# Reordered opening of an eight-core attention and channel-mix layer: Wk stored piece by piece, fewer PE transposes, an earlier lead of the normalisation

## The diff under test

- `NPE` goes from 20 to 12: groups 12 to 19 are turned by DMA too. A pair is turned in the queue's step of its second group, right behind the store of that group, where it was turned one step later.
- Wk lies in DRAM as eight contiguous pieces, in the order in which they are loaded.
- In the opening VectorE casts piece 7 and makes the key feature of group 2 before it takes the statistics of group 4; blocks 4 and 5 of M wait for a key feature only, and not also for block 2 and 3 being moved out.
- The statistics run up to 9, 11 and 13 groups in steps 4, 5 and 6 (before: 8, 9 and 10), and 7 ahead up to step 13; before, 7 ahead was reached in step 14.
- The queue on SyncE issues the store of a group before the next load of `x`; GpSimd sums key features, and issues its loads, three groups later at first, then two, one and none.

```diff
--- before.py
+++ after.py
@@ -48,14 +48,14 @@
     LAST = (4, 8)
     G0 = CH[0][1]
     NM = 16 * len(CH)
-    NPE = 20
+    NPE = 12
 
     nc = bass.Bass("TRN2", target_bir_lowering=False)
 
     x_h = nc.dram_tensor("x", [S, T, C], F32, kind="ExternalInput").ap()
 
 
-    w_h = {nm: nc.dram_tensor(nm, [2, 128, NCH, 512] if nm == "wk" else [128, NCH, C],
+    w_h = {nm: nc.dram_tensor(nm, [NCH, 128, 2, 512] if nm == "wk" else [128, NCH, C],
                               F32, kind="ExternalInput").ap() for nm in WNAMES}
     bo_h = nc.dram_tensor("bo", [128, C], F32, kind="ExternalInput").ap()
     mu_h = nc.dram_tensor("mu", [128, 2 * NCH], F32, kind="ExternalInput").ap()
@@ -198,7 +198,7 @@
 
     def summed(gg):
 
-        return min(gg + (4 if gg < 8 else 5 if gg < 11 else 6 if gg < 14 else 7 if gg < 17 else 8), NGG)
+        return min(gg + (4 if gg < 4 else 5 if gg < 5 else 6 if gg < 6 else 7 if gg < 14 else 8), NGG)
 
     def applied(gg):
 
@@ -251,10 +251,10 @@
             mb, h, j = 16 * n + b, b // 8, b % 8
             g0, size = CH[n]
             pe.wait_ge(sem["dv_kf"], job(g0 + size - 1, h) + 1)
-            if mb >= 2:
-                pe.wait_ge(*m_done(mb - 2))
             if 4 <= mb < 6:
                 pe.wait_ge(sem["dv_kf"], mb + 3)
+            elif mb >= 2:
+                pe.wait_ge(*m_done(mb - 2))
             for gg in range(g0, g0 + size):
                 m = pe.matmul(PS[m_bank(mb)][:, :], xn_tm[xslot(gg)][:, j * 128:(j + 1) * 128],
                               kf_tm[gg % 16][:, HS[h]], start=(gg == g0),
@@ -580,10 +580,10 @@
         w_cast(5)
         k_feature(1, 0)
         w_cast(6)
+        k_feature(2, 0)
+        w_cast(7)
         sums(4)
         moments(4)
-        w_cast(7)
-        k_feature(2, 0)
         k_feature(3, 0)
         apply(4)
         sums(5, (0,))
@@ -865,7 +865,7 @@
 
         for gg in range(NGG):
             s, g = gg // NG, gg % NG
-            gp.wait_ge(sem["dv_kf"], job(gg, 1) + 1)
+            gp.wait_ge(sem["dv_kf"], job(gg + (3 if gg < 32 else 2 if gg < 40 else 1 if gg < 48 else 0), 1) + 1)
             if g == 0:
                 if s > 0:
                     gp.wait_ge(sem["gp_ksb"], s)
@@ -933,7 +933,7 @@
         def load_w(i):
             cs = slice(2 * (i % 4), 2 * (i % 4) + 2)
             sp.dma_start(wst[i // 4][:, cs, :],
-                         w_h["wk"][i // 4, :, cs, :]).then_inc(sem["d_w%d" % i], 16)
+                         w_h["wk"][i]).then_inc(sem["d_w%d" % i], 16)
 
         def load_p2w(nm):
             sp.dma_start(WT[nm].rearrange("p c n -> p (c n)"),
@@ -955,12 +955,11 @@
         sp.dma_start(mu, mu_h).then_inc(sem["d_mu"], 16)
         for gg in range(NGG):
             sp.wait_ge(sem["dv_xn"], gg + 1)
+            store_xn(gg)
             if 6 <= gg + 4 < NGG:
                 load_x(gg + 4)
-            store_xn(gg)
-            if gg > NPE and gg % 2 == 0:
-                turn_pair(gg - 2)
-        turn_pair(NGG - 2)
+            if gg > NPE and gg % 2 == 1:
+                turn_pair(gg - 1)
 
         sp.wait_ge(sem["d_ws"], 16 * NCH * len(P2W))
         load_p2w("wq")
@@ -1056,11 +1055,11 @@
     def blocks(a):
         return np.ascontiguousarray(w(a).reshape(C, C // 128, 128).transpose(2, 1, 0))
 
-    def halves(a):
-        b = blocks(a)
-        return np.ascontiguousarray(b.reshape(128, C // 128, 2, C // 2).transpose(2, 0, 1, 3))
-
-    ws = {"wq": blocks(L0_attn_wq), "wk": halves(L0_attn_wk), "wv": blocks(L0_attn_wv),
+    def eighths(a):
+        b = blocks(a).reshape(128, C // 256, 2, 2, C // 2)
+        return np.ascontiguousarray(b.transpose(3, 1, 0, 2, 4).reshape(C // 128, 128, 2, C // 2))
+
+    ws = {"wq": blocks(L0_attn_wq), "wk": eighths(L0_attn_wk), "wv": blocks(L0_attn_wv),
           "wo": blocks(L0_attn_wo), "wr": blocks(L0_ffn_W_r), "wkf": blocks(L0_ffn_W_k),
           "wvf": blocks(L0_ffn_W_v)}
     bo = np.ascontiguousarray(np.broadcast_to(w(L0_attn_bo).reshape(1, C), (128, C)))
```

## The computation

```python
xn = layernorm(x)                                   # [16, 4096, 1024] float32
q, k, v = heads(xn @ wq.T), heads(xn @ wk.T), heads(xn @ wv.T)   # 16 heads
qf, kf = elu(q) + 1, elu(k) + 1
kv = einsum("bhsd,bhse->bhde", kf, v)
attn = einsum("bhsd,bhde->bhse", qf, kv) / (sum(qf * sum_s(kf)) + eps)
# channel mix: xr, xk are mixtures of xn with the token before it
ffn = sigmoid(xr @ W_r) * (square(relu(xk @ W_k)) @ W_v)
y = x + attn @ wo.T + bo + ffn
```

## Baseline

| what | value |
|---|---|
| median of 3 runs | 1610.06 us (1608.71 to 1835.8) |
| the profiled execution's own time | 1608.67 us |
| its span (slowest core) | 1607.1 us |
| TensorE (PE) busy | 1593.9 us (99%) |
| VectorE (DVE) / ScalarE (ACT) / GpSimd (POOL) busy | 1093.9 / 694.2 / 316.4 us |
| chain that ended last | PE 97%, DMA 2% |
| 30 to 45 us: PE busy, granted clock | 10.78 of 15 us, 0.92 |
| 45 to 60 us: PE busy, granted clock, DMA share | 15.00 of 15 us, 0.97, 0.67 |
| 60 to 80 us: PE busy, granted clock, DMA share | 20.00 of 20 us, 1.00, 0.90 |

### One profiled run, no edit

The page is one execution under the profiler, slowest core; times in us unless marked ns, Lnnn a source line. Parts: engine busy times, 40 slices in busy tenths (PEclk is TensorE's granted clock), DMA queues, the critical chain, the costliest instruction groups (busy, mean ns, idle before and its releaser), DMA issues.

```text
span 1607.1 us, 25325 instructions; the slowest of 8 cores (1604.8 to 1607.1 us)
## 1 busy us (share of the span) xinstructions
PE 1593.9 (99%) x7666; PEld 725.6 (45%) x7666; DVE 1093.9 (68%) x1626; ACT 694.2 (43%) x1212; POOL 316.4 (20%) x188
## 2 busy tenths in 40 slices
PE   8999999999999999999999999999999999999999
PEld 3444444544444444444444444444444444444444
DVE  5877777666466767667676766868676676867664
ACT  5754444344336353443434344353434434343440
POOL 1533333343311101112010110201011020101101
PEclk9999999999999999999999999999999999999999
DMA  8789999996447333333342333233343333423322
GB/s 256 180 208 182 199 199 186 181 192 148 119 99 220 103 73 106 95 79 110 83 119 70 93 96 90 98 84 102 79 101 96 82 107 84 110 79 93 95 74 74
DMA packets 179811, 194.55 MB, mean 121 GB/s; under 512 B 120288, under 2 KB 138720, under 8 KB 179040
## 3 DMA queue, kind: packets, MB, share of 16 engines
q1 hardware_dynamic: 172768, 180.36, 43.1%
q0 software_dynamic: 6912, 12.59, 6.4%
HBM read 124.30 MB, written 62.91 MB: 116 GB/s over the span
## 4 chain that ended last, share of the span: by engine, by line
PE 97%; DMA 2%; DVE 0%; issue 0%; ACT 0%; SPq 0%; DVEq 0%; ACTq 0%
PE B L363 14%; PE B L346 14%; PE B L432 14%; PE B L402 14%; PE B L418 14%; PE B L259 14%; PE B L231 13%; DMA x_tm<-x 2%; PE B L374 1%; PE B L219 0%; PE B L283 0%; PE B L387 0%; DVE xn_tm L481 0%; PE B L245 0%; DVE bnst L467 0%
## 5 line engine op out<-in xcount | busy, mean ns | idle before, releaser
L896 POOL TENSOR_TENSOR xb<-xb,bo_bc 128x1024 f32<-128x1024 f32 x64 | 153.6, 2400 | 978.1 <-DVE qm L645 510.2
L259 PE MATMUL B<-kf_tm,xn_tm 128*128 128x512 bf16 x1024 | 240.6, 380 | 2.1 <-DVE MT L507 2.1
L418 PE MATMUL B<-WT_wvf,k_act 128*128 128x512 bf16 x1024 | 239.3, 379 | 0.0
L402 PE MATMUL B<-WT_wr,xr 128*128 128x512 bf16 x1024 | 236.7, 379 | 0.0
L363 PE MATMUL B<-xk,WT_wkf 128*128 128x512 bf16 x1024 | 227.4, 379 | 0.0
L231 PE MATMUL B<-WT_wk,XF 128*128 128x512 bf16 x960 | 226.8, 380 | 0.0
L842 ACT ACTIVATE th<-B 128x512 f32<-128x512 f32 x128 | 76.3, 597 | 345.8 <-PE B L402 172.9
L346 PE MATMUL B<-XF,WT_wq 128*128 128x512 bf16 x1024 | 224.1, 379 | 0.0
L875 POOL TENSOR_TENSOR ks<-ks,kf_tm 128x1024 f32<-128x1024 f32 x62 | 132.2, 2132 | 254.0 <-DVE kf_tm L490 253.7
L490 DVE SCALAR_TENSOR_TENSOR kf_tm<-B,ae 128x512 bf16<-128x512 f32 x128 | 88.1, 689 | 119.2 <-PE B L259 57.1
L814 ACT ACTIVATE ae<-ae 128x512 f32<-128x512 f32 x128 | 80.4, 630 | 197.3 <-DVE ae L657 197.1
(11 more groups left out here) (74 smaller groups left out, 1639.0 us busy)
## 6 DMA issues: line engine op xcount, KB each, us to landing
xb<-x SPq DMA_DIRECT2D x64, 512.0 KB, 3.5
x_tm<-x SPq DMA_DIRECT2D x63, 512.0 KB, 6.2
y<-xb SPq DMA_DIRECT2D x63, 512.0 KB, 2.8
xn<-xn_tm SPq DMA_DIRECT2D x64, 256.0 KB, 6.4
ae<-rec SPq DMA_DIRECT2D x64, 256.0 KB, 5.7
wst<-wk SPq DMA_DIRECT2D x4, 512.0 KB, 10.1
WT_wv<-wk SPq DMA_DIRECT2D x4, 512.0 KB, 18.6
WT_wv<-wv POOLq DMA_DIRECT2D x8, 256.0 KB, 6.3
```

Source lines behind the costliest of these rows:

```text
L259: m = pe.matmul(PS[m_bank(mb)][:, :], xn_tm[xslot(gg)][:, j * 128:(j + 1) * 128], kf_tm[gg % 16][:, HS[h]], start=(gg == g0), stop=(gg == ...
L402: m = pe.matmul(PS[par][:, :], xr[ti % 2][:, c, gs], WT["wr"][:, c, HS[par]], start=(c == 0), stop=(c == NCH - 1))
L418: m = pe.matmul(PS[2 + par][:, :], k_act[:, c, gs], WT["wvf"][:, c, HS[par]], start=(c == 0), stop=(c == NCH - 1))
L896: gp.tensor_tensor(xb[ga % 3], xb[ga % 3], bo_bc, ALU.add).then_inc(sem["gp_xb"], 1)
```

## On the chip

Run time stayed within half a per cent, up by 0.41%.

The changed kernel takes 1616.76 us (median of 6 runs, 1615.49 to 1620.13) against 1610.4 us for the kernel before: 1.0041 times as long, 95% interval 1.0029 to 1.0052. It is slower by 6 to 7 us. The profiled execution took 1617.31 us, with a span of 1615.8 us.

The account below looks back on a forecast made before the run. TensorE, busy 99% of the span, was taken to set the end. Transposes -3.5, opening -3.3 and tight supply +1.8 gave -5.0 us: 1605.0 us from 1610.06, range 1601.5 to 1609.0, with chance 0.98 of staying within 2%.

Parts of the forecast that it names:

- The transposes: PE transposes of groups 12 to 19 removed from TensorE: eight sets at 0.44 us, 3.5 us gained.
- The opening: Two TensorE waits, 2.10 us for piece 7's cast and 2.13 us for a block of M: 3.3 us gained together.
- The supply of x: Steps 5 and 6: VectorE stands for x of groups 10 and 12, M waits; 1.8 us lost, first turned pair included.
- The first turned pair: First pair turned by DMA: 6.5 us store and 10.0 us turn within about four steps; shares the 1.8 us loss.
- The queue: SyncE queue's new order: the prediction gave it no term and no size.
- The other side: Statistics wait 3 us each, group 12's pair 4 us late, clock lower: 12 us against 6.8 gain, about 1615 us.

## Looking back

### Why the prediction was wrong

The main cause of the slowdown is the lead of the normalisation, which VectorE builds in steps 4 to 6, before the x for it can be there. On the slowest core VectorE then stands 4.9 and 3.7 us for the x of groups 10 and 12, TensorE waits behind it, and its granted clock is 0.88 in the mean of that stretch. The work from the point where TensorE turns group 5 to the point where it turns group 11 takes 42.3 us in place of 32.9 on the median core. Put into the old kernel by itself, this schedule cost 0.38% (0.24 to 0.52), about 6 us. The second cause is the SyncE queue, which turns a pair right behind its store: it waits for that store, loads go out late, and single cores lose up to 6 us more after 100 us. The spread of the eight spans grew from 2.3 to 9.4 us. In the mean of the eight cores the opening gave 3.4 us, the stretch from group 5 to group 11 cost 9.4, the one up to the first turning of kv gave 2.8, and the one up to the second phase cost 1.3: 4.5 us in all. The rest is the slowest core standing further from the others.

- **The transposes.** Eight sets at 0.44 us were to give 3.5 us. From turning group 11 to turning kv the kernel took 203.3 us in place of 206.9 on undisturbed cores, 3.6 us. The number came out; no run has the fewer transposes alone.
- **The opening.** 3.3 us were to come back from two waits of TensorE of 2.10 and 2.13 us. Both are gone, and group 5 is turned at 39.4 us in place of 42.9 on the median core: 3.5 us. Right at that point. With the opening changed alone, 1 to 2 us of it went back at the next move of M out of TensorE's result banks, and the whole kernel showed no difference (0.9998, 0.9982 to 1.0014). The point at which a gain is read is not the end of the kernel.
- **The supply of x, the step that failed.** The mechanism was named: x asked for about one step of 5 us ahead, a landing of 6.5 us, VectorE standing in steps 5 and 6. Its size was put at 1.8 us together with the first turned pair, and it measured 9.4 us on the median core, 6.1 of them with the lead alone. No sum stood behind the 1.8 us: a landing of 6.5 us less a step of 5 is 1.5 us for each of two loads, 3 us already. VectorE's two waits measured 2.5 to 5.1 and 2.3 to 3.9 us on the eight cores. Three things came on top. The load stands behind the store in the changed queue and lands later: with only the load put first in the changed kernel the stretch took 39.6 us, not 42.3. VectorE takes 2.5 us of statistics in a row ahead of a move of M, and TensorE waits 2.0 us for it with no DMA in it; 0.7 to 1.8 us of such a wait come with the opening alone. And a wait of TensorE can cost more than its length: the slowest core idles 6.7 us in this stretch and loses 11.2, its granted clock at 0.88, while a core that kept the full clock idled 7.7 us and lost about 8.
- **The first turned pair.** It was to share in the 1.8 us. In the changed kernel TensorE never waits for it, as it comes late itself: the term was nothing. Once the lead is built slowly (in steps 4, 6 and 8), TensorE waits 0.2 to 3.9 us for it on five cores of eight, and with the queue of before as well 2.3 to 5.0 us on every core.
- **The queue, a second step that failed.** The prediction put it at nothing: it did not see that the turn now waits for a store issued just ahead of it, with every later load behind that wait. Those waits took 15 to 82 us in all on the cores of before and 104 to 139 us after. This shows in the chain of the slowest core (start us, us, what):

```profile
330.12 6.90 DMA xn<-xn_tm
337.09 3.84 SPq L930
...
341.08 0.46 SPq L920
...
341.64 10.20 DMA x_tm<-x
...
357.36 13.48 DMA x_tm<-x
...
374.00 2.35 PE B L259 x8
```

The queue stands 6.9 us until a store has landed, issues the turn for 3.84 us, and only then the next store and load, at 341.64, though VectorE had normalised the group that frees its buffer by 336.9 (timeline of DVE, 336.10 and 0.80 us long). That load takes 10.2 us, the next one in the chain 13.5, and TensorE idles 2.89 us ahead of 374.00. The Trainium skill, "DMA: Bandwidth & Descriptors", section "Anatomy of one DMA — SWDGE (gpsimd) path", says that a wait on a semaphore is served by the issuing sequencer before it dispatches, and that the DMA engines do not wait. The trace agrees for SyncE, as the waits at the turn (up to 8.9 us each on this core) stand in the queue's own row.
- **The other side.** The prediction named waits in steps 5 and 6, a first pair 4 us late and a lowered clock, some 12 us of loss and 1615 us, and its range left that out. The median is 1616.76 us. The waits and the clock came, the late pair did not, and the queue's waits, which it did not name, took its place: that 1615 lies so near is in part luck. Neither estimate looked at the slowest of eight cores. The chain of causes was right in its first part and too small by a factor of about five.

With the lead built in steps 4, 6 and 8 the changed kernel took 1.0045 times as long as before, with the old queue 1.0038, with both 1.0011. In the changed kernel each of the two is enough to lose the gain, so mending one alone does not show in the time. Even with both mended it is not faster than before: the first turned pair then comes late on every core. What stays open: why the new queue costs nothing measurable in the old kernel (1.0005), which turns from group 20 on, and several us once pairs are turned from group 12 on. It is not the changed opening: with opening, queue and GpSimd's delay all changed, but the old lead and the turning from group 20 on, the kernel took 0.9990 (0.9973 to 1.0007). More DMA work in the same stretch is likely, but no run separates the pairs of groups 12 to 19 from the deeper lead. How much the contiguous layout of Wk gave within the opening was not separated either; its last four pieces land in 15.2 us where they took 18.6.

### What to carry to other kernels

Before a producer's lead is deepened, look at when its input is asked for: with four buffers and a load issued when the buffer four groups back is freed, two groups in one step use up a lead that the loads don't have. Compare the time from issue to landing with the time from the freeing of the buffer to its next use, and add what stands ahead in the queue. In an in-order DMA queue put between a store and the transfer that reads it back at least one other group's work. And on eight cores judge a change by the slowest: a wait that hits one core in eight costs as much as one that hits all.

### What the runs showed of the hardware

- A wait of TensorE costs its length or more, and not by a fixed rate. In the changed kernel with the lead built in steps 4, 6 and 8 and the queue of before, the eight cores waited 2.3 to 5.0 us for the first turned pair and came to the first turning of kv later by 1.0 to 1.7 times that wait, against an undisturbed core. After 4.95 us on core 4 the next eight products took 3.57 us (1.89 elsewhere), with a granted clock of 0.81 and 0.85 in the stretches from 80 to 90 and from 90 to 100 us. After 2.56 us on core 0 they took 1.89 us, after 2.40 us on core 6 3.37 us. The Trainium skill, "TensorE: Matmul & The Clock Gate", section "What's actually happening", describes a gate that lets the array run at half rate when the engine has been idle. The trace agrees, as 3.57 us are nearly twice 1.89, 1.2 against 2.4 GHz.
- One DMA turn of a pair keeps the SyncE queue 1.8 to 7.7 us at its issue in the kernels before and after (median of a core 3.4 to 5.0 us), a load or store mostly 0.3 to 0.5 us. In the chain above it was 3.84 us in which nothing else was issued.
